# Cross-attention: one burst of scores, one burst of value products, four shared PSUM banks, and a new order on four engines

## What was changed

The two rings of two banks for scores and value products become one ring of four. On TensorE both halves of the scores now stand together, and both pairs of value products as well. The first half of the query transposes goes ahead of the output projection, the second between its two halves. The four probability transposes, the feed-forward product and the first query projection follow. The input transposes go behind the value products. ScalarE and VectorE are put in a matching order; on VectorE the input statistics come first in a step, all four row maxima follow closely, and the sum of squares of the second query half moves one step later. During start-up the low half of the feed-forward weight is made in one step instead of two. GpSimd's order stays.

```diff
         tr = Ring(banks("b_tr"), sem("b_tr_full"), [
-            ("xd", LF, xdt_lo_done, 1, 1), ("pt0", LA, pt_done, 4, 1), ("pt1", LA, pt_done, 4, 2), ("qt0", LT, qt_done, 2, 1),
-            ("xt", LX, xt_lo_done, 1, 1), ("pt2", LA, pt_done, 4, 3), ("pt3", LA, pt_done, 4, 4), ("qt1", LT, qt_done, 2, 2)])
+            ("xd", LF, xdt_lo_done, 1, 1), ("qt0", LT, qt_done, 2, 1), ("qt1", LT, qt_done, 2, 2), ("pt0", LA, pt_done, 4, 1),
+            ("pt1", LA, pt_done, 4, 2), ("pt2", LA, pt_done, 4, 3), ("pt3", LA, pt_done, 4, 4), ("xt", LX, xt_lo_done, 1, 1)])
...
-        sim = Ring(banks("b_sim"), sem("b_sim_full"), [(f"sim{g}", LS, exp_done, 16, 4 * g + 4) for g in range(4)])
-        av = Ring(banks("b_av"), sem("b_av_full"), [(f"av{j}", LA, ot_lo_done, 2, j + 1) for j in range(2)])
+        heads = Ring(banks("b_heads", 4), sem("b_heads_full"), [(f"sim{g}", LS, exp_done, 16, 4 * g + 4) for g in range(4)] + [
+            (f"av{j}", LA, ot_lo_done, 2, j + 1) for j in range(2)])
...
 # ScalarE, step
                 exponentials(s - LS, 0)
+                query_t(s - LT, 0)
+                exponentials(s - LS, 1)
+                query_t(s - LT, 1)
                 probs_t(s - LA, 0)
-                exponentials(s - LS, 1)
                 probs_t(s - LA, 1)
...
-                query_t(s - LT, 0)
-                out_t(s - LA, 0)
...
                 exponentials(s - LS, 2)
-                query(s - LQ, 0)
                 probs_t(s - LA, 2)
                 probs_t(s - LA, 3)
+                exponentials(s - LS, 3)
...
-                exponentials(s - LS, 3)
-                query_t(s - LT, 1)
+                query(s - LQ, 0)
+                out_t(s - LA, 0)
+                out_t(s - LA, 1)
...
                 query(s - LQ, 1)
-                out_t(s - LA, 1)
...
 # TensorE, step
-                scores(s - LS, 0)
+                scores(s - LS)
+                query_t(s - LT, 0)
                 output(s - LO, 0)
+                query_t(s - LT, 1)
+                output(s - LO, 1)
                 probs_t(s - LA, 0)
-                output(s - LO, 1)
                 probs_t(s - LA, 1)
...
-                query_t(s - LT, 0)
-                values(s - LA, 0)
-                scores(s - LS, 1)
+                probs_t(s - LA, 2)
+                probs_t(s - LA, 3)
+                query(s - LQ, 0)
+                for j in range(2):
+                    values(s - LA, j)
                 t = s - LX
                 if t.exists():
                     pe.wait_ge(xn_done, t.count(1, 1))
                     transposes(t, "xt", [xn[:, t.pair, k * P:(k + 1) * P] for k in range(KT)])
-                query(s - LQ, 0)
-                probs_t(s - LA, 2)
-                probs_t(s - LA, 3)
                 query(s - LQ, 1)
-                query_t(s - LT, 1)
-                values(s - LA, 1)
```

More of the change, by code:

```diff
@@ L922, in pair_of, with banks @@
             return [sem(f"{name}{i}") for i in range(2)]
-        def banks(name):
-            return [ctx.enter_context(nc.psum_tensor(f"{name}{i}", [P, 512], F32)) for i in range(2)]
+        def banks(name, n=2):
+            return [ctx.enter_context(nc.psum_tensor(f"{name}{i}", [P, 512], F32)) for i in range(n)]
         wq_hi, wq_lo = sb("b_wq_hi", [P, KT, INNER], F32R), sb("b_wq_lo", [P, KT, INNER], F32R)
@@ L1012, in wq_raw @@
             return stage[:, k // 2, INNER * (k % 2):INNER * (k % 2 + 1)]
-        wf_banks = sim.banks + av.banks
+        wf_banks = heads.banks
         block = ctx.enter_context(nc.Block())
@@ L1125, in probabilities @@
                     return
-                heads = slice(4 * g, 4 * g + 4)
+                slots = slice(4 * g, 4 * g + 4)
                 pool.wait_ge(inv_done, t.count(4, g + 1))
-                pool.tensor_tensor(prob[:, t.pair, heads, 0:KEYS], prob[:, t.pair, heads, 0:KEYS],
-                                   inv[:, t.pair, heads].unsqueeze(2).broadcast_to([P, 4, KEYS]), ALU.mult).then_inc(prob_done, 1)
+                pool.tensor_tensor(prob[:, t.pair, slots, 0:KEYS], prob[:, t.pair, slots, 0:KEYS],
+                                   inv[:, t.pair, slots].unsqueeze(2).broadcast_to([P, 4, KEYS]), ALU.mult).then_inc(prob_done, 1)
             def output_rstd(t):
@@ L1201, in step @@
                     if t.after(1):
-                        act.wait_ge(av.full, av.filled(t - 1, "av1"))
+                        act.wait_ge(heads.full, heads.filled(t - 1, "av1"))
                     for j in range(2):
@@ L1205, in step @@
                                        ACT.Copy).then_inc(v_own_done, 1)
-                query_t(s - LT, 0)
+                exponentials(s - LS, 2)
+                probs_t(s - LA, 2)
+                probs_t(s - LA, 3)
+                exponentials(s - LS, 3)
+                t = s - LS + 1
+                if t.exists() and t.chunk == 0:
+                    act.wait_ge(k_loaded, t.batch(16, 16))
+                    if t.after(1):
+                        act.wait_ge(heads.full, heads.filled(t - 1, "sim3"))
+                    for j in range(2):
+                        act.activation(kt[:, 4 * j:4 * j + 4], kt_stage[:, 4 * j:4 * j + 4], ACT.Copy).then_inc(kt_done, 1)
+                query(s - LQ, 0)
                 out_t(s - LA, 0)
+                out_t(s - LA, 1)
                 t = s - LX
@@ L1213, in step @@
                     act.activation(xt_hi[:, t.pair], tr.bank(t, "xt")[:].rearrange("p (k c) -> p k c", k=KT), ACT.Copy).then_inc(xt_hi_done, 1)
-                exponentials(s - LS, 2)
-                query(s - LQ, 0)
-                probs_t(s - LA, 2)
-                probs_t(s - LA, 3)
[L1218 to L1224, removed]
-                exponentials(s - LS, 3)
-                query_t(s - LT, 1)
                 query(s - LQ, 1)
-                out_t(s - LA, 1)
                 if s.base is None and s.off in (1, 2):
@@ L1247, in exponentials @@
                     act.activation(prob[:, t.pair, n, 0:KEYS],
-                                   sim.bank(t, f"sim{g}")[:, (n - 4 * g) * KPAD:(n - 4 * g) * KPAD + KEYS], ACT.Exp,
+                                   heads.bank(t, f"sim{g}")[:, (n - 4 * g) * KPAD:(n - 4 * g) * KPAD + KEYS], ACT.Exp,
                                    bias=shift[:, t.pair, n:n + 1], scale=q_inv[:, t.off % 4, h:h + 1],
@@ L1258, in probs_t @@
                 if t.after(1):
-                    act.wait_ge(av.full, av.filled(t - 1, f"av{j // 2}"))
+                    act.wait_ge(heads.full, heads.filled(t - 1, f"av{j // 2}"))
                 act.activation(pt[0:KEYS, 4 * j:4 * j + 4], tr.bank(t, f"pt{j}")[0:KEYS, :].rearrange("p (h c) -> p h c", h=4), ACT.Copy).then_inc(pt_done, 1)
@@ L1279, in query_t @@
                 if t.after(1):
-                    act.wait_ge(sim.full, sim.filled(t - 1, f"sim{2 * j + 1}"))
+                    act.wait_ge(heads.full, heads.filled(t - 1, f"sim{2 * j + 1}"))
                 act.activation(qt[:, 4 * j:4 * j + 4], tr.bank(t, f"qt{j}")[:].rearrange("p (i c) -> p i c", i=4), ACT.Copy).then_inc(qt_done, 1)
@@ L1285, in out_t @@
                     return
-                act.wait_ge(av.full, av.filled(t, f"av{j}"))
+                act.wait_ge(heads.full, heads.filled(t, f"av{j}"))
                 if t.after(1):
                     act.wait_ge(proj.full, proj.filled(t - 1, "out"))
-                act.activation(ot_hi[:, 4 * j:4 * j + 4], av.bank(t, f"av{j}")[:].rearrange("p (i c) -> p i c", i=4), ACT.Copy).then_inc(ot_hi_done, 1)
+                act.activation(ot_hi[:, 4 * j:4 * j + 4], heads.bank(t, f"av{j}")[:].rearrange("p (i c) -> p i c", i=4), ACT.Copy).then_inc(ot_hi_done, 1)
             steps(act, step, NTILES, LF)
@@ L1339, in step @@
             def step(s):
[L1340 to L1344, removed]
                 t = s
@@ L1351, in step @@
                     dve.bn_aggr(moments[:, p], stats[:, 0]).then_inc(moments_done, 1)
-                reciprocals(s - LS, 0)
+                largest(s - LS, 0)
+                t = s - LF
+                if t.exists():
+                    dve.wait_ge(xdt_hi_done, t.count(1, 1))
+                    dve.tensor_tensor(xdt_lo[:], tr.bank(t, "xd")[:].rearrange("p (k c) -> p k c", k=KT), xdt_hi[:].bitcast(F32), ALU.subtract).then_inc(xdt_lo_done, 1)
                 largest(s - LS, 1)
+                largest(s - LS, 2)
+                squares(s - LT, 1)
+                largest(s - LS, 3)
                 t = s - LU
@@ L1359, in step @@
                     dve.bn_aggr(f_moments[:], stats[:, 2]).then_inc(f_moments_done, 1)
+                reciprocals(s - LS, 0)
+                t = s
+                if t.exists():
+                    p = t.pair
+                    dve.wait_ge(rstd_done, t.count(1, 1))
+                    if t.after(2):
+                        dve.wait_ge(tr.full, tr.filled(t - 2, "xt"))
+                    dve.tensor_scalar(xn[:, p], x_in[:, p], moments[:, p, 0:1], rstd[:, p], ALU.subtract, ALU.mult).then_inc(xn_done, 1)
```

(47 more changed lines are left out.)

## The program it belongs to

```python
xn = layer_norm(x, g_norm)
q = xn @ Wq                                  # 512 -> 1024, 16 heads of 64
k, v = split(ctx @ Wkv)                      # with a null key and value in front: 121 keys
q, k = l2norm(q) * q_scale, l2norm(k) * k_scale
sim = einsum('bhid,bhjd->bhij', q, k) * 8.0
attn = softmax(sim)
out = einsum('bhij,bhjd->bhid', attn, v) @ Wout
x = x + layer_norm(out, g_out)
x = x + mx_quantize(layer_norm(x)) @ mx_quantize(w).T + bias
```

## Where the time went without the edit

| | |
|---|---|
| Time, median of 3 runs | 2849.09 us (2847.32 to 2853.36) |
| Time of the profiled execution | 2853.33 us |
| Its span in the trace | 2851.6 us |
| TensorE (PE) busy | 2703.6 us, 95% of the span |
| VectorE (DVE) busy | 1718.0 us, 60% |
| ScalarE (ACT) busy | 1384.8 us, 49% |
| GpSimd (POOL) busy | 1285.7 us, 45% |
| Mean granted TensorE clock | 0.979 of full speed |

### Profiler output for the unedited kernel

How to read it: one execution, slowest core, us unless ns; L and a number is a source line. 1 busy time by engine, 2 the same in 40 slices (tenths; PEclk the granted TensorE clock), 3 DMA queues, 4 the chain that set the end, 5 groups by cost and what they waited for, 6 DMA issues and landing times.

```text
span 2851.6 us, 76460 instructions
## 1 busy us (share of the span) xinstructions
PE 2703.6 (95%) x28304; PEld 2219.7 (78%) x28304; DVE 1718.0 (60%) x3562; ACT 1384.8 (49%) x3699; POOL 1285.7 (45%) x1627
## 2 busy tenths in 40 slices
PE   8997999999999999995699999999999999999996
PEld 6876878877887778784578888888888888888875
DVE  3434555555555555553667777777777777777764
ACT  3322333333333333332476666666666666666662
POOL 3442111121111211122467776677766776667763
PEclk9998999999999999998799999999999999999998
DMA  4432211111111111112101111111111111111100
GB/s 145 134 99 76 70 47 47 47 47 54 50 47 47 47 53 50 47 39 88 60 24 49 52 54 47 33 47 52 53 47 33 47 54 51 47 33 47 53 25 23
DMA packets 78982, 154.22 MB, mean 54 GB/s; under 512 B 16656, under 2 KB 16656, under 8 KB 78256
## 3 DMA queue, kind: packets, MB, share of 16 engines
q1 hardware_dynamic: 78768, 150.98, 17.1%
HBM read 101.47 MB, written 49.48 MB: 53 GB/s over the span
## 4 chain that ended last, share of the span: by engine, by line
PE 32%; DVE 6%; POOL 5%; issue 5%; ACT 3%; DMA 0%; DVEq 0%; POOLq 0%; ACTq 0%; SPq 0%
PE b_proj L189 21%; PE b_tr L1475 5%; PE b_sim L1493 3%; PE b_av L1516 3%; POOL stage L1128 2%; DVE b_top L1422 1%; ACT stage L1247 1%; DVE b_shift L1427 1%; DVE b_stats L1349 0%; DVE b_f_norm L1385 0%; DVE b_f_q L1306 0%; POOL b_q_inv L1146 0%; DVE b_xt_lo L1398 0%; DVE b_ot_lo L1453 0%; POOL b_o_rstd L1137 0%
## 5 line engine op out<-in xcount | busy, mean ns | idle before, releaser
L1247 ACT ACTIVATE stage<-b_sim,b_shift,b_q_inv 128x121 f32<-128x121 f32 x1024 | 448.7, 448 | 230.8 <-DVE b_shift L1427 228.8
L355 POOL TENSOR_TENSOR a_kv_prev<-a_kv_sum,a_own_head 128x264 f32<-128x264 f32 x96 | 72.2, 772 | 621.8 <-DVE a_kv_sum L458 395.4
L1128 POOL TENSOR_TENSOR stage<-stage,b_inv 128x484 f32<-128x484 f32 x256 | 254.7, 995 | 168.6 <-DVE b_inv L1436 168.6
L189 PE MATMUL b_proj<-b_wo_hi,b_ot_hi 128*128 128x512 f32 x512 | 214.5, 419 | 0.0
L189 PE MATMUL b_proj<-b_wq_hi,b_xt_hi 128*128 128x512 f32 x512 | 214.2, 418 | 0.0
L189 PE MATMUL b_proj<-b_wq_hi,b_xt_lo 128*128 128x512 f32 x512 | 203.2, 397 | 0.0
L1247 ACT ACTIVATION_READ_ACCUMULATOR stage<-b_sim,b_shift,b_q_inv 128x1 f32 x1024 | 203.1, 198 | 0.0
L189 PE MATMUL b_proj<-b_wq_lo,b_xt_hi 128*128 128x512 f32 x512 | 203.0, 397 | 0.0
L189 PE MATMUL b_proj<-b_wo_hi,b_ot_lo 128*128 128x512 f32 x512 | 201.9, 394 | 0.0
L189 PE MATMUL b_proj<-b_wo_lo,b_ot_hi 128*128 128x512 f32 x512 | 201.5, 394 | 0.0
L370 ACT ACTIVATE a_neg<-a_proj 128x512 f32<-128x512 f32 x128 | 76.5, 597 | 232.6 <-PE a_proj L189 232.6
(11 more groups left out here) (198 smaller groups left out, 7554.4 us busy)
## 6 DMA issues: line engine op xcount, KB each, us to landing
a_x_in<-in_x SPq DMA_DIRECT2D x64, 256.0 KB, 2.7
a_x_res<-in_x SPq DMA_DIRECT2D x64, 256.0 KB, 2.6
x_scratch<-a_x_out SPq DMA_DIRECT2D x64, 256.0 KB, 2.0
b_x_in<-x_scratch SPq DMA_DIRECT2D x64, 256.0 KB, 2.6
b_x_res<-x_scratch SPq DMA_DIRECT2D x64, 256.0 KB, 2.8
out<-b_y_out SPq DMA_DIRECT2D x64, 256.0 KB, 2.0
keys_scratch<-c_kt SPq DMA_DIRECT2D x16, 488.0 KB, 6.2
b_kt_stage<-keys_scratch SPq DMA_DIRECT2D x16, 488.0 KB, 4.1
```

Source lines behind the costliest of these rows:

```text
L189: last = pe.matmul(out, a[k], b[k], start=(start and k == 0 and j == 0), stop=(stop and k == n - 1 and j == 2))
L355: pool.tensor_tensor(kv_prev[:, 2 * j:2 * j + 2].rearrange("p g (h c) -> p g h c", h=HG), kv_sum[:, j].unsqueeze(2).broadcast_to([P, 2, HG ...
L1128: pool.tensor_tensor(prob[:, t.pair, heads, 0:KEYS], prob[:, t.pair, heads, 0:KEYS], inv[:, t.pair, heads].unsqueeze(2).broadcast_to([P, 4 ...
L1247: act.activation(prob[:, t.pair, n, 0:KEYS], sim.bank(t, f"sim{g}")[:, (n - 4 * g) * KPAD:(n - 4 * g) * KPAD + KEYS], ACT.Exp, bias=shift[ ...
```

## Expected

TensorE was taken to bound the kernel, with only idle time and transition losses to win. From 2849 us, 6 us at transitions and 4 us of idle time came off, giving 2839 us, 8 in 10 between 2825 and 2851.

## On the chip

New time over old: 0.9838, so faster.

| | before | after |
|---|---|---|
| Time, median | 2848.2 us (2846.15 to 2853.36) | 2803.04 us (2800.95 to 2807.19) |
| Span of the profiled execution | 2851.6 us | 2803.2 us |

The kernel became faster by 45 us: the ratio is 0.9838, with a 95% interval of 0.9826 to 0.985. The prediction was 2839 us with a range down to 2825, so the direction was right and the size was four to five times too small.

The account below looks back on a forecast made before the run.

Parts of the forecast that it names:

- TensorE sets the pace: Cross-attention phase, steady stretch: TensorE is busy 1233.6 of 1240.0 us, so only idle time and losses between matmul kinds can return.
- Two entries into small matmuls go and one comes: TensorE, per tile: two burst entries at 0.09 us net go, one costing 0 to 0.18 us comes; 6 us over 64 tiles.
- 4 of the 6.4 us of idle time go: TensorE, steady stretch: 4 us of idle time vanish because keys and query transposes are copied far ahead of the scores.
- Start and drain stay as they are: Start and drain of the kernel: left unchanged in the forecast, give or take 5 us.
- No new wait: Copies and bank releases by ScalarE and VectorE: all over 1 us ahead of their use, except one close case.
- the closest case: First query projection's bank: normalisation expected in about 3 us, about 4.4 us available; if still 4.7 us, TensorE waits 0.3 us per tile.

## Review

### Why the prediction was right in its direction and wrong in its size

The main cause of the measured 45 us is that TensorE changes less often between using its array whole and using it divided: some 34 of the 48 us between the two traces. Scores use half of the rows and value products half of the columns; transposes and large products use all. Before, each tile had seven such changes: into and out of the first half of the scores, into the first value products, from those straight into the second half of the scores, out of it, and into and out of the second value products. After, there are four. Over 57 steady steps, with the same 8894 records of matmuls, TensorE's busy time fell by 33.5 us, 0.59 us per step or 0.2 us per change saved. Of the rest, 5.5 us were idle time of TensorE in these steps and 9.1 us lie in the drain; neither came back when the scores and the value products were split again, so both belong to the rest of the change: the shared ring and the new order of three engines (TensorE, ScalarE and VectorE). With the value products alone split in two again the kernel took 2825.2 us, with the scores alone split 2827.9 us, with both 2847.9 us, against 2803.0 us with the change whole and 2848 to 2850 us before it. Those splits add two, two and four changes per step, and the step grew from 21.57 to 21.92, 21.96 and 22.30 us: 0.17 to 0.2 us per change each time. The kernel with both splits has one change more than the kernel before and is level with it only because it kept the shorter drain and has no idle time in the steady steps. With scores made to use the whole array (each then the sum of two heads' scores), the same split of the scores cost 2.6 us instead of 25, and nothing in the 57 steps (1311.27 us in one burst and in two).

The Trainium skill states this rule ("TensorEngine Tiling (Array Packing)", Tiling Modes, Key Properties): "Changing tiling mode (not just tile) drains the TensorE". The traces here agree in that each change costs time, and give the price in this kernel, 0.17 to 0.2 us per change; the draining itself is no row of a trace.

The steps of the prediction, one by one:

- *TensorE sets the pace, and only its idle time and its losses between kinds of matmuls can be won.* Right. No arithmetic went, and after the change TensorE is busy through all of 57 steady steps (1229.56 of 1229.56 us).
- *Two entries into small matmuls go and one comes, at a net 0.09 us each: 0.1 us per tile, 6 us in all.* This is the term that failed: it measured 0.59 us per step, 33.5 us in 57 steps. A loss between kinds of matmuls was the right thing to look for, but three things made it small. First, only the way in was priced, not the way out: a burst of 32 scores takes 1.99 us where two of 16 took 2.17 us. Second, value products and scores that stood back to back were taken for one burst, but they divide the array in different ways, so their border was a change as well: TensorE's weight loads sat idle there for 0.17 us, as they did between transposes and value products. Third, four transposes took 0.53 us ahead of value products and 0.36 us ahead of a large product, and half of this 0.17 us was put down as merely moved; in the runs with the scores or the value products split again, the transposes between the two bursts took 0.59 us instead of 0.41 us, 0.18 us on top of what the bursts lose (a burst of 16 value products takes 1.02 us and one of 32 takes 1.90 us).
- *4 of the 6.4 us of idle time go.* Close: in the 57 steps all 5.5 us went. The reason given, that keys and query transposes are now copied earlier, was not the recorded one: TensorE had waited for exponentials to leave a score bank, and they were late in the step after each copy of keys.
- *Start and drain stay as they are, give or take 5 us.* Missed by the drain. The start moved by 0.2 us, but the drain became 9.1 us shorter, outside the 5 us. With the input statistics and the final addition put back in VectorE's old places, 5.0 us of that came back: in the last steps the quantisation again stood behind an addition that waits for the feed-forward product. With the scores and the value products split again it stayed at 106.5 us, so no part of it comes from the fewer changes. The other 4 us were not isolated; the granted clock in the drain was 0.88 before and 0.92 after, and what that is worth was not separated.
- *No new wait; the closest case is the bank that the output normalisation frees, needed 4.4 us after the output projection.* Right. The normalisation was done after 3.5 us (about 3 was forecast), and the query projection started 4.4 us after the output projection. The 4.7 us that the prediction gave for the normalisation before were counted from the feed-forward product; from the transposes that followed the output projection, as the 3.5 us are, it was 5.05 us (2009.83 to 2014.88). It was a real danger: with the input statistics and the final addition in VectorE's old places, TensorE's weight loads did wait for that normalisation, and the 57 steps took 5.5 us longer.

### What to carry to other kernels

When TensorE is saturated, count per step how often it changes between matmuls on the whole array, on half of its rows and on half of its columns (the pair of numbers in a row: 128\*128 and 128\*121 were one kind here, 64\*128 and 121\*64 two others), price both sides of each change from start to start, and treat going from one divided shape to the other as a change too. Busy time on TensorE is not a floor: here 2.7% of it in the steady stretch went without removing a matmul. Whether the shared ring of four banks is needed for the longer bursts was not tried.

### What the runs showed of the hardware that was not expected

- A change between a whole and a divided array costs TensorE 0.17 to 0.2 us at the full granted clock (1.00), and the profile counts it as busy (1229.56 of 1229.56 us with four changes in each step). It shows in the starts, and as weight loads that sit idle for 0.17 us with "issue" as the cause.
- The change costs about the same where scores on half the rows follow value products on half the columns directly: the weight loads sat idle for 0.17 us there too, and the first two pairs of scores came after 0.21 us each instead of 0.11 us.
- Scores that use half the rows are worth their changes: 32 records took 1.99 us with the two halves of the array side by side (the records start in pairs, 0.01 us apart), and 3.57 us on the whole array (2020.34 to 2023.91 with the scores on the whole array in one burst), where the kernel took 89 us more.
